# First-layer attention: the mask added by VectorE in PSUM, the probabilities scaled by ScalarE

### What does this kernel compute?

```python
band = jnp.abs(i - j) < WINDOW                       # WINDOW = 128
scores = jnp.where(band[None, None], -jnp.inf, scores)
attn = jax.nn.softmax(scores, axis=-1)
out = jnp.einsum('bhqk,bhkd->bhqd', attn, v)
```

### What was edited?

In the first layer, the matmul with the identity that adds the mask to the first bank of scores is taken out. VectorE adds the mask to these scores in PSUM (128 x 256, or 128 x 128 for the first and last block of queries) ahead of the row maximum, and waits for that addition. The scaling of the probabilities (128 x 896) goes from VectorE to ScalarE, as the first instruction of the next step's list; the reciprocal stays on VectorE and becomes the first instruction of the next step's list, ahead of that step's mask and maximum.

```diff
--- before.py
+++ after.py
@@ -201,7 +201,7 @@
             "g0_ready", "g0_stored",
 
             "tabs_loaded", "w_loaded0", "w_loaded1", "w_hi_done", "w_ready", "prep_psum", "raw_ready", "swapped", "roped",
-            "q_hi_done", "q_ready", "k_hi_done", "k_ready", "v_psum", "v_hi_done", "v_evac", "scores_ready", "negmax_ready", "exp_done", "recip_ready", "scaled",
+            "q_hi_done", "q_ready", "k_hi_done", "k_ready", "v_psum", "v_hi_done", "v_evac", "scores_ready", "masked", "negmax_ready", "exp_done", "recip_ready", "scaled",
             "t_full", "t_hi_done", "t_evac", "pv_done", "o_hi_done", "o_lo_done",
             "oproj_psum", "oproj_evac", "rope_mul",
 
@@ -867,10 +867,7 @@
                         keys = slice(part[0], part[-1] + 1, step)
                         rhs = tuple(k[:].rearrange("p a (k n) -> p (a k) n", n=P)[:, keys, :] for k in (kT_hi, kT_lo))
                         dst = psum[:, 2 * (t % 2) + bi, 0:n * P]
-                        last = hilo(pe, dst, lhs, rhs, True, bi == 1)
-                        if bi == 0:
-                            m = mask_k[:, 0 if qi > 0 else 1:1 if qi == NT - 1 else 2, :].rearrange("p a n -> p (a n)")
-                            pe.matmul(dst[:, 0:m.shape[1]], ident_b[:], m, start=False, stop=True)
+                        last = hilo(pe, dst, lhs, rhs)
                     last.then_inc(s["scores_ready"], 1)
 
                 def transposes(t):
@@ -1228,6 +1225,11 @@
                                    .rearrange("p a n -> p (a n)")[:, 0:KEYS], ACT.Exp, bias=stat[:, 0, t % 4:t % 4 + 1],
                                    accum_out=stat[:, 1, t % 4:t % 4 + 1]).then_inc(s["exp_done"], 1)
 
+                def scale(t):
+                    act.wait_ge(s["recip_ready"], N0 + t + 1)
+                    act.activation(probs[:, t % 3, :], probs[:, t % 3, :], ACT.Copy, scale=stat[:, 2, t % 4:t % 4 + 1])\
+                        .then_inc(s["scaled"], 1)
+
                 def t_hi(t):
 
                     for k in range(2):
@@ -1253,6 +1255,8 @@
                 for t in range(LAST + 1):
                     g = t // TG
                     c, part = pv_parts(t)
+                    if 1 <= t < NS + 1:
+                        scale(t - 1)
                     early = t < NS and (t < 2 or t in LUMP_AT or v_step(t) is not None or oproj_at(t) is not None)
                     if t % TG == TG - 1 and g + 1 < KV0:
                         k_hi(g + 1, 0)
@@ -1493,17 +1497,19 @@
                 dve.drain()
 
                 def negmax(t):
+                    qi = unit_of(t)[1]
+                    m = mask_k[:, 0 if qi > 0 else 1:1 if qi == NT - 1 else 2, :].rearrange("p a n -> p (a n)")
+                    sl = psum[:, 2 * (t % 2), 0:m.shape[1]]
                     dve.wait_ge(s["scores_ready"], N0 + t + 1)
+                    dve.tensor_tensor(sl, sl, m, ALU.add).then_inc(s["masked"], 1)
+                    dve.wait_ge(s["masked"], N0 + t + 1)
                     dve.tensor_reduce(stat[:, 0, t % 4:t % 4 + 1], psum[:, 2 * (t % 2):2 * (t % 2) + 2, :]
                                       .rearrange("p a n -> p (a n)")[:, 0:KEYS], AX.X, ALU.max, negate=True)\
                         .then_inc(s["negmax_ready"], 1)
 
-                def scale(t):
+                def recip(t):
                     dve.wait_ge(s["exp_done"], N0 + t + 1)
                     dve.reciprocal(stat[:, 2, t % 4:t % 4 + 1], stat[:, 1, t % 4:t % 4 + 1]).then_inc(s["recip_ready"], 1)
-                    dve.wait_ge(s["recip_ready"], N0 + t + 1)
-                    dve.tensor_scalar(probs[:, t % 3, :], probs[:, t % 3, :], stat[:, 2, t % 4:t % 4 + 1], None, ALU.mult)\
-                        .then_inc(s["scaled"], 1)
 
                 def t_lo(t):
 
@@ -1538,12 +1544,12 @@
                 for t in range(LAST + 1):
                     g = t // TG
                     c, part = pv_parts(t)
+                    if 1 <= t < NS + 1:
+                        recip(t - 1)
                     if t < NS:
                         negmax(t)
                     if t % TG == TG - 1 and g + 1 < KV0:
                         k_lo(g + 1, 0)
-                    if 1 <= t < NS + 1:
-                        scale(t - 1)
                     if oproj_at(t) is not None:
                         add_out(oproj_at(t))
                     if part == 1:
```

### What did one profiled run look like?

How to read it: one execution, slowest core, us unless ns; L and a number is a source line. 1 busy time by engine, 2 the same in 40 slices (tenths; PEclk the granted TensorE clock), 3 DMA queues, 4 the chain that set the end, 5 groups by cost and what they waited for, 6 DMA issues and landing times.

```text
span 3666.9 us, 57663 instructions
## 1 busy us (share of the span) xinstructions
PE 3422.9 (93%) x21536; PEld 2736.2 (75%) x21536; DVE 2548.2 (69%) x4837; ACT 1867.4 (51%) x3842; POOL 1321.1 (36%) x1431
## 2 busy tenths in 40 slices
PE   5899999999999997999879999999999999979998
PEld 3688888888888886744347888888888888866443
DVE  4677767766776777688456777677677767767883
ACT  2455545555555553177624555555555545522774
POOL 2533333434433321334135343434333333223331
PEclk8999999999999998899979999999999999987999
DMA  4211110101111010000022110101111110100001
GB/s 155 69 30 35 30 35 24 44 22 43 30 30 38 24 64 32 12 14 17 22 90 71 27 41 24 44 18 41 35 30 35 30 35 24 58 32 12 16 16 43
DMA packets 75958, 137.03 MB, mean 37 GB/s; under 512 B 14274, under 2 KB 14788, under 8 KB 75172
## 3 DMA queue, kind: packets, MB, share of 16 engines
q1 hardware_dynamic: 73316, 128.11, 12.4%
q10 hardware_dynamic: 2368, 5.24, 0.4%
HBM read 76.29 MB, written 9.83 MB: 23 GB/s over the span
## 4 chain that ended last, share of the span: by engine, by line
PE 82%; DVE 5%; ACT 5%; issue 4%; POOL 2%; DMA 1%; POOLq 0%; SPq 0%; DVEq 0%; ACTq 0%
PE psum L233 20%; PE psum L235 19%; PE psum L234 19%; PE psum L884 10%; PE psum L1036 4%; ACT p L1310 3%; PE psum L1014 3%; PE psum L995 2%; PE psum L873 1%; PE psum L1049 1%; PE psum L1005 1%; DVE nm L1649 1%; DVE junk L1646 1%; DVE probs L1505 1%; DMA pr_x<-in_x 0%
## 5 line engine op out<-in xcount | busy, mean ns | idle before, releaser
L1514 DVE TENSOR_TENSOR pT_lo<-psum,pT_hi 128x512 fp32r<-128x512 f32 (+1 forms) x1024 | 590.4, 618 | 476.8 <-ACT pT_hi L1236 476.8
L1227 ACT ACTIVATE probs<-psum,stat 128x896 f32<-128x896 f32 x512 | 518.7, 1013 | 324.9 <-DVE stat L1497 323.0
L1236 ACT ACTIVATE pT_hi<-psum 128x512 fp32r<-128x512 f32 (+1 forms) x1024 | 500.9, 544 | 319.0 <-PE psum L884 309.3
L1497 DVE TENSOR_REDUCE stat<-psum 128x1 f32<-128x896 f32 x512 | 553.2, 1081 | 4.4 <-PE psum L235 4.2
L1505 DVE TENSOR_SCALAR probs<-probs,stat 128x896 f32<-128x896 f32 x512 | 492.0, 961 | 18.2
L233 PE MATMUL psum<-pT_hi,v_lo 128*128 128x256 f32 x1792 | 500.5, 279 | 4.1 <-issue 3.8
L235 PE MATMUL psum<-pT_hi,v_hi 128*128 128x256 f32 x1792 | 499.8, 279 | 0.0
L234 PE MATMUL psum<-pT_lo,v_hi 128*128 128x256 f32 x1792 | 498.6, 278 | 0.0
L604 POOL TENSOR_TENSOR qT_lo<-q_f,qT_hi 128x512 fp32r<-128x512 f32 x128 | 166.3, 1299 | 870.7 <-ACT qT_hi L1158 870.7
L884 PE MATMUL psum<-ident,probs 128*128 128x128 f32 x3584 | 475.1, 273 | 0.2
L233 PE MATMUL psum<-kT_hi,qT_lo 128*128 128x512 f32 (+1 forms) x1024 | 458.7, 448 | 5.3 <-ACT probs L1227 5.3
(11 more groups left out here) (229 smaller groups left out, 7035.6 us busy)
## 6 DMA issues: line engine op xcount, KB each, us to landing
swp<-raw SPq DMA_DIRECT2D x320, 128.0 KB, 2.4
w_st<-in_wq SPq DMA_DIRECT2D x64, 256.0 KB, 2.6
w_st<-in_wo SPq DMA_DIRECT2D x64, 256.0 KB, 2.6
pr_x<-in_x SPq DMA_DIRECT2D x1, 4096.0 KB, 14.0
xn<-in_x ACTq DMA_DIRECT2D x2, 2048.0 KB, 9.1
w_st<-in_wk SPq DMA_DIRECT2D x16, 256.0 KB, 2.6
w_st<-in_wv SPq DMA_DIRECT2D x16, 256.0 KB, 2.6
g_scratch<-xn SPq DMA_DIRECT2D x2, 2048.0 KB, 8.2
```

The costliest lines, as they stand in the source:

```text
L1227: act.activation(probs[:, t % 3, :], psum[:, 2 * (t % 2):2 * (t % 2) + 2, :] .rearrange("p a n -> p (a n)")[:, 0:KEYS], ACT.Exp, bias=stat ...
L1236: act.activation(pT_hi[:, (t // 2) % 2, 4 * k:4 * k + n, (t % 2) * P:(t % 2 + 1) * P], psum[:, TA + k, 0:n * P].rearrange("p (k n) -> p k ...
L1497: dve.tensor_reduce(stat[:, 0, t % 4:t % 4 + 1], psum[:, 2 * (t % 2):2 * (t % 2) + 2, :] .rearrange("p a n -> p (a n)")[:, 0:KEYS], AX.X, ...
L1514: dve.tensor_tensor(pT_lo[dst], psum[:, TA + k, 0:n * P].rearrange("p (k n) -> p k n", k=n), pT_hi[dst].bitcast(F), ALU.subtract).then_inc ...
```

### How long did it take before?

| What | Value |
|---|---|
| time, median of 3 runs | 3670.72 us (3667.02 to 3672.57) |
| the profiled execution's own time | 3668.66 us |
| its span | 3666.9 us |
| busy, TensorE matmul (PE) | 3422.9 us (93%) |
| busy, VectorE (DVE) | 2548.2 us (69%) |
| busy, ScalarE (ACT) | 1867.4 us (51%) |
| busy, GpSimd (POOL) | 1321.1 us (36%) |
| granted TensorE clock, mean | 0.963 of full speed |
| chain that ended last, by engine | PE 82%, DVE 5%, ACT 5%, issue 4%, POOL 2%, DMA 1% |
| of it, mask matmuls (line 873) | 1% |
| of it, scaling on VectorE (line 1505) | 1% |

### Did it help?

Run time went down by 1.7%.

The kernel takes 3609.09 us after the change (median of 4 runs, 3608.26 to 3610.35), beside 3671.24 us before: a ratio of 0.983, with a 95% interval of 0.982 to 0.985. That is 62 us less.

What follows compares the result with a forecast made beforehand. The prediction took TensorE to bound the first layer's attention. From 3670.7 us it took off 54 us for the mask matmuls and added 6 us of new waits: 3622 us, between 3596 and 3652.

Steps and rivals of the forecast that it cites:

- TensorE sets the pace, so its saved time is gained: First layer's attention: TensorE busy 394.91 of 400 us; what leaves its list is gained unless another engine takes its place.
- The mask matmuls cost 54 us, with half the price for those of half the columns: TensorE's list, 512 steps: 384 x 0.12 us plus 128 x 0.06 us, 54 us saved, all on the path.
- About 6 us given back by ScalarE's longer list: Small new waits in short steps and the last group of heads, which no later projections fill: some 6 us lost.
- 3.7 us a step, as forecast: ScalarE's work per step: 2.7 us before plus about 1.0 us for the scaling, 3.7 us of about 5.0.
- VectorE's fell to 3.2 us, as forecast: VectorE's work per step: from 3.7 us, less 0.96 for scaling, plus about 0.42 for the mask's addition and a short wait.
- The scaling's move is a cost that ScalarE can carry: ScalarE gains a 128x896 pass of about 1.0 us a step; only small new waits expected, some 6 us.
- A slower kernel through ScalarE's line of exponential, reciprocal, scaling and splits (3694 us): Steps without projections: TensorE waits for ScalarE's 3.4 us line; 0.3 us in half the steps costs 77 us; slower: chance 0.09.

### Why was the prediction right, and which of its terms were off?

The main cause of the gain: the change takes one mask matmul out of each of the 512 steps of a TensorE that had hardly any idle time there, and each had cost a slot of 0.12 us: by so much the mask matmul and the one behind it took longer than that one alone (0.30 beside 0.18 us). 512 x 0.12 is 61 us; 62 us were measured (3671.24 to 3609.09 us). With the 512 mask matmuls kept but narrowed to 32 columns the kernel took 3672.18 us, so it is the slot that counts and not the columns.

That TensorE could keep nearly all of it has a second cause, in VectorE's list. The output of the value products is split into two parts (oT_hi by ScalarE, oT_lo by VectorE), and TensorE can neither reuse the output's PSUM bank nor project the output before VectorE's part is done. Before the change the scaling stood ahead of this split in VectorE's list with little harm (8.4 us of TensorE's waits ended right behind the split), while TensorE still had the mask to do. With the mask moved to VectorE and the scaling left in its place, the kernel took 3664.2 us, and TensorE's waits that end right behind the split came to 58.9 us, beside 7.6 us after the change.

- **TensorE sets the pace, so its saved time is gained.** Right. Over 400 us in the middle of the stage it was busy 394.91 us before and 395.03 us after. But it holds only while the other lists deliver in time: with the mask moved and the scaling left on VectorE, nearly all of it was lost.
- **The mask matmuls cost 54 us, with half the price for those of half the columns.** This term was too small by 6 to 8 us. In the chain of waits a mask of 128 columns adds 0.07 us itself, which seems to bear the halving out; but it makes the matmul behind it 0.06 us longer than a mask of 256 columns does, and the two take 0.30 us at either width, beside 0.18 us without the mask. Halving by columns was the step that failed. At the full price for all steps the sum gives 61 us (512 x 0.12), or 60 us by the trace, in which a step's block of scores is 117 ns longer with the mask.
- **About 6 us given back by ScalarE's longer list.** Next to none was. ScalarE's work rose to 295.64 us of 400 us; at 1269.1 / 255 = 4.98 us a step this is 3.7 us a step, as forecast, and VectorE's fell to 3.2 us, as forecast. TensorE's wait for the exponential went from 5.3 to 5.8 us in all. Without this term and with the right price of the slot, the sum is 3671 - 61 = 3610 us, beside 3609.09 us measured. That it comes so close is partly chance, for this sum leaves out some 5 us that the scaling's move gains by itself, and small losses such as the 3.8 us by which the rest of the profiled execution grew.
- **The scaling's move is a cost that ScalarE can carry.** That is so, but it is only half of it: the forecast never asked what the kernel would do without this move, and had no term for the split. Here it was lucky, for the scaling has to leave its place ahead of the split before the mask can go to VectorE with gain. It isn't VectorE's load as a whole that matters: with the whole scaling kept on VectorE and only put behind the output's split, together with its reciprocal, VectorE was busy 2668.8 us, more than before the change (2548.2 us), and the kernel took 3608.51 us, as fast as the change. It is what stands ahead of the split: there stood an addition, a maximum, a wait for the exponential, a reciprocal and a scaling, while TensorE finished its scores and then needed the split. With the scaling in that place cut to a seventh of its columns, the kernel took 3628.29 us.
- **A slower kernel through ScalarE's line of exponential, reciprocal, scaling and splits (3694 us).** It didn't come. The exponential and the scaling of a step are used by TensorE two steps later, and its waits for the exponential were two, 5.8 us in all. The 0.3 us that this rival took for ScalarE's wait for the reciprocal stands in no row of before; after the change it was 212.1 us in 512 steps, 0.41 us each, and still TensorE didn't wait for it.

The scaling moved alone, with the mask still on TensorE, took 3665.91 us: 5 us less than before, so by itself it is worth little.

### What carries over to other kernels?

On an engine that bounds the kernel, count a small matmul by the slot that it takes (here 0.12 us at 32, 128 or 256 columns), and read its price in the chain of waits together with the matmul behind it. When work is moved to another engine, look not only at that engine's busy share but at what will stand ahead of the results that the bounding engine waits for next; putting the late-needed work behind them can be worth as much as moving it to a third engine (3608.51 and 3609.09 us here). And two halves of a change can be worth little one by one (the mask's move 7 us, the scaling's 5 us) and much together (62 us).

### What did the runs show of the hardware that was not expected?

- A mask matmul narrowed to 32 columns, into columns that nobody reads, cost as much as one of 256: the block of scores took 1346 and 1343 ns, and 1226 ns without a mask matmul. With only 32 columns of weights in place of 128 besides, 512 such matmuls among matmuls with 128 cost 94 us more (3766.1 beside 3672.18 us): about 0.18 us each. The load's own record took 92 ns with 32 columns of weights and 95 ns with 128, and the kernel with fewer weights became slower, so no run here shows that the loading is what the slot costs.
- The same scaling on VectorE took two very different times. In the kernel with the mask moved alone, 296 of 512 met no GpSimd instruction and took 687 ns on the mean, and 216 overlapped with one and took 1348 ns. On ScalarE, after the change, it took 1027 to 1067 ns throughout: 1049 ns on the mean for the 310 that overlapped with a GpSimd instruction and 1046 ns for the other 202. Why the two engines differ in this, no run shows. So beside GpSimd the scaling made VectorE's list longer ahead of the split, but that isn't the whole of the loss: of the 58.9 us of waits right behind the split, 34.1 us followed a slow scaling and 24.8 us one of 687 ns.
- With a seventh of the columns, the scaling on VectorE still took 872 ns on the mean beside a GpSimd instruction, and 287 ns without: 585 of the 872 ns came with the meeting.
